# Attention denominators in row quadrants of one bank, inverses spread over heads by matrix products, two operations moved to other engines

## The edit

The denominators of a half are made by eight products instead of sixteen, each with 32 stationary columns (a table of heads, zero beyond 16) and 128 tokens moving, so that tile t lies in rows 32t to 32t+31 of one bank, heads down and tokens across. The reciprocals are taken of that 128x128 block. ScalarE's spreading and the eight transposes are replaced by eight products of 16 rows, which spread each head's inverse over its 16 output rows, tile t into a bank of its own; ScalarE then copies four blocks of 256 columns instead of two of 512. The first cast of the up weights moves from GpSimd to VectorE, and the store of the second half's third tile from SyncE's queue to ScalarE's. The banks are dealt anew, the lists of all engines are put in another order around these steps, and the runs of zero products of the attention stage become 3, 8, 3, 3 and 3 long, where there was one of 5.

```diff
-RT_BANK = ((6, 5), (6, 5))
+RT_BANK = ((0, 1, 4, 5), (0, 1, 3, 4))
-DEN_BANK = (5, 7)
+DEN_BANK = (6, 7)
-SC_BANK = ((0, 1, 2, 3), (1, 2, 3, 4), (0, 1, 2, 3), (0, 1, 2, 3), (0, 1, 2, 3), (0, 1, 2, 3), (0, 1, 2, 3), (0,
-    1, 2, 3))
+SC_BANK = ((0, 1, 4, 5), (0, 1, 4, 5), (0, 1, 4, 5), (0, 1, 4, 5), (0, 1, 4, 5), (0, 1, 4, 5), (0, 1, 4, 5), (0,
+    1, 3, 4))
...
-                for t in (2, 3):
-                    sp.wait_ge(res_done, b * N_DN + (6 + t))
-                    sp.dma_start(out_t[1, :, t], xr[:, 1, t]).then_inc(x_stored[1], 16)
+
+                sp.wait_ge(res_done, b * N_DN + 9)
+                sp.dma_start(out_t[1, :, 3], xr[:, 1, 3]).then_inc(x_stored[1], 16)
...
                 if split:
-                    up16(0)
+                    rest_of_constants()
...
-            def spread_inverse(b, h):
-
-                act.wait_ge(inverse_done, b * 2 + (h + 1))
-                nc.scalar.activation(inverse_rows.rearrange("p t (h d) -> p (t h) d", d=D),
-                                     inverse[:, :, :].rearrange("p t h -> p (t h)").unsqueeze(2).broadcast_to([P, T * H, D]),
-                                     ACT.Copy).then_inc(inverse_spread, 1)
-
-            def copy_rden(b, h, i):
-                act.wait_ge(rt_done, b * N_VP + (2 * h + i + 1))
+            def copy_rden(b, h, t):
+                act.wait_ge(rt_done, b * 2 + (h + 1))
                 if h:
 
-                    act.wait_ge(o_done, b * N_CH + (2 * i + 2))
-                nc.scalar.activation(rden[:, 2 * i:2 * i + 2].rearrange("p t f q -> p (t f q)"),
-                                     ps[:, RT_BANK[h][i], :], ACT.Copy).then_inc(rden_ready, 1)
+                    act.wait_ge(o_done, b * N_CH + (t + 1))
+                nc.scalar.activation(rden[:, t].rearrange("p f q -> p (f q)"), ps[:, RT_BANK[h][t], 0:E],
+                                     ACT.Copy).then_inc(rden_ready, 1)
 
...
+            def store_tile(b):
+                act.wait_ge(res_done, b * N_DN + 8)
+                act.dma_start(out_t[1, :, 2], xr[:, 1, 2]).then_inc(x_stored[1], 16)
 
...
                 dve.wait_ge(den_done, b * 2 + (h + 1))
                 if h:
-                    dve.wait_ge(inverse_spread, b * 2 + 1)
-                nc.vector.tensor_scalar(den[:, :], ps[:, DEN_BANK[h], 0:T * H], DEN_EPS, None, ALU.add).then_inc(den_taken, 1)
+                    dve.wait_ge(rt_done, b * 2 + 1)
+                nc.vector.tensor_scalar(den[:, :], ps[:, DEN_BANK[h], 0:P], DEN_EPS, None, ALU.add).then_inc(den_taken, 1)
                 own(den_taken, b * 2 + (h + 1))
-                nc.vector.reciprocal(inverse[:, :, :].rearrange("p t h -> p (t h)"), den[:, :]).then_inc(inverse_done, 1)
+                nc.vector.reciprocal(inverse[:, :], den[:, :]).then_inc(inverse_done, 1)
...
-                dve.wait_ge(rden_ready, b * N_VP + (n // 2 + 1))
+                dve.wait_ge(rden_ready, b * N_CH + (n + 1))
                 dve.wait_ge(pv_done, b * N_CH + (n + 1))
...
+                for f in range(KE):
+                    nc.vector.tensor_scalar(head_at[:, f:f + 1], row_no[:, QUAD - 1:QUAD], float(D),
+                                            float(-D - P * f), ALU.mult, ALU.add)
...
                                                     in1=head_end, op0=ALU.is_lt, op1=ALU.mult))
+                for f in range(KE):
+                    nc.vector.tensor_scalar(head_rows[:, f].rearrange("p (h d) -> p h d", d=D), head_base,
+                                            head_at[:, f:f + 1], None, ALU.is_equal)
+                    for v in range(2):
+                        at = H * v + (H // 2) * f
+                        nc.vector.tensor_copy(head_cols[:, f, at:at + H // 2], same_head[:, 0:P:D])
...
                 second_ln_apply(b)
+                if split:
+                    up16(0)
                 lo_of_xt(split, b, 1, 0)
...
@@ -1351,22 +1358,21 @@
             def denominators(b, h):
 
                 pe.wait_ge(z_done, b * 4 + (2 * h + 2))
-                for t in range(T):
-                    for f in range(KE):
-                        at = t * H + f * (H // 2)
-                        last = nc.tensor.matmul(ps[:, DEN_BANK[h], at:at + H // 2], z[:, f, t * P:t * P + P],
-                                                same_head[:, 0:P:D], start=(t == 0 and f == 0), stop=True,
+                for f in range(KE):
+                    for t in range(T):
+                        last = nc.tensor.matmul(ps[QUAD * t:QUAD * t + QUAD, DEN_BANK[h], 0:P], head_cols[:, f, :],
+                                                z[:, f, t * P:t * P + P], start=(f == 0), stop=(f == KE - 1),
                                                 skip_group_check=True)
                 last.then_inc(den_done, 1)
 
-            def transpose_inverse(b, h, i):
-
-                pe.wait_ge(inverse_spread, b * 2 + (h + 1))
-                for t in (2 * i, 2 * i + 1):
-                    for f in range(KE):
-                        col = (t % 2) * E + f * P
-                        last = nc.tensor.transpose(ps[:, RT_BANK[h][i], col:col + P],
-                                                   inverse_rows[:, t, f * P:f * P + P], ident[:, :])
+            def spread_inverses(b, h):
+
+                pe.wait_ge(inverse_done, b * 2 + (h + 1))
+                for f in range(KE):
+                    for t in range(T):
+                        rows = slice(QUAD * t, QUAD * t + H)
+                        last = nc.tensor.matmul(ps[:, RT_BANK[h][t], f * P:f * P + P], head_rows[rows, f, :],
+                                                inverse[rows, :], start=True, stop=True)
                 last.then_inc(rt_done, 1)
 
...
-                down(split, b, 8)
-                down(split, b, 9)
                 down(split, b, 10)
                 down(split, b, 11)
+                pe.wait_ge(silu_done, b * N_GU + 11)
+                project_qk(split, b, 0, 0)
+                pe.wait_ge(h_done, b * N_H + 11 + 2)
+                project_v(split, b, 0, 0)
+                pe.wait_ge(silu_done, b * N_GU + 12)
+                project_qk(split, b, 0, 1)
+                pe.wait_ge(h_done, b * N_H + 12 + 2)
+                project_v(split, b, 0, 1)
+                xt_read(split, b, 5)
+                project_qk(split, b, 0, 2)
+                xt_read(split, b, 6)
+                project_qk(split, b, 0, 3)
+                pe.wait_ge(res_done, b * N_DN + 3)
+                transpose_xn(b, 4, 0)
+                pe.wait_ge(res_done, b * N_DN + 4)
+                keep_clock(2, 3)
+                transpose_xn(b, 4, 1)
                 pe.wait_ge(lin_done, b * N_PROJ + 1)
+                keep_clock(6, 8)
                 transpose_k(b, 0, 0)
-                pe.wait_ge(h_done, b * N_H + 12 + 2)
+                xt_read(split, b, 7)
+                pe.wait_ge(v_done, b * N_VP + 2)
+                pe.wait_ge(lin_done, b * N_PROJ + 2)
+                score(b, 0)
+                pe.wait_ge(lin_done, b * N_PROJ + 3)
                 transpose_k(b, 0, 1)
-                pe.wait_ge(v_done, b * N_VP + 1)
-                pe.wait_ge(res_done, b * N_DN + 3)
-                pe.wait_ge(lin_done, b * N_PROJ + 3)
+                pe.wait_ge(lin_done, b * N_PROJ + 4)
+                project_qk(split, b, 1, 0)
                 pe.wait_ge(ktok_done, b * N_VP + 1)
-                keep_clock(0, 5)
-                score(b, 0)
-                denominators(b, 0)
-                pe.wait_ge(lin_done, b * N_PROJ + 4)
-                project_v(split, b, 0, 1)
-                pe.wait_ge(res_done, b * N_DN + 4)
-                transpose_xn(b, 4, 0)
+                project_qk(split, b, 1, 1)
+                pe.wait_ge(low_masked, b * N_CH + 1)
+                pe.wait_ge(high_masked, b * N_CH + 1)
+                score(b, 1)
+                xt_read(split, b, 8)
+                project_qk(split, b, 1, 2)
                 pe.wait_ge(ktok_done, b * N_VP + 2)
-                transpose_inverse(b, 0, 0)
-                pe.wait_ge(den_taken, b * 2 + 1)
-                transpose_inverse(b, 0, 1)
-                pe.wait_ge(v_done, b * N_VP + 2)
                 key_value_products(b, 0)
-                pe.wait_ge(rden_ready, b * N_VP + 1)
-                transpose_xn(b, 4, 1)
-                pe.wait_ge(low_masked, b * N_CH + 1)
+                pe.wait_ge(lin_done, b * N_PROJ + 5)
                 past_and_values(b, 0)
-                pe.wait_ge(high_masked, b * N_CH + 1)
-                xt_read(split, b, 7)
-                score(b, 1)
-                pe.wait_ge(ku_masked, b * 2 + 1)
-                project_qk(split, b, 1, 0)
-                xt_read(split, b, 8)
-                project_qk(split, b, 1, 1)
-                pe.wait_ge(o_done, b * N_CH + 1)
                 pe.wait_ge(low_masked, b * N_CH + 2)
                 pe.wait_ge(high_masked, b * N_CH + 2)
                 score(b, 2)
-                project_qk(split, b, 1, 2)
```

(144 more changed lines are left out.)

250 lines of the change are left out of this document (109 added, 141 removed).

## The computation

```python
def _L0_attn_ref(x, qkv_w, qkv_b, out_w, out_b):      # H = 16 heads, D = 16
    q, k, v = jnp.split(x @ qkv_w + qkv_b, 3, axis=-1)    # each to (b, H, l, D)
    q_prime, k_prime = elu(q) + 1.0, elu(k) + 1.0
    kv_cumsum = jnp.cumsum(jnp.einsum('bhld,bhle->bhlde', k_prime, v), axis=2)
    context = jnp.einsum('bhld,bhlde->bhle', q_prime, kv_cumsum)
    norm = jnp.einsum('bhld,bhld->bhl', q_prime, jnp.cumsum(k_prime, axis=2))
    output = context / (norm[..., None] + EPS)
    return output.transpose(0, 2, 1, 3).reshape(b, l, e) @ out_w + out_b

def _L0_ffn_ref(x, w_gate, w_up, w_down):             # 256 -> 768 -> 256, int weights / 127
    return (silu(x @ wg.T) * (x @ wu.T)) @ wd.T

x = x + 0.5 * _L0_ffn_ref(_layernorm(x), ...)
x = x + _L0_attn_ref(_layernorm(x), ...)
x = x + 0.5 * _L0_ffn_ref(_layernorm(x), ...)
```

## The kernel as it stood

| what | value |
|---|---|
| time, median of 3 runs | 140.42 us (140.30 to 141.08) |
| the profiled execution | 141.03 us, span 139.2 us |
| busy in the span: TensorE products | 128.6 us (92%) |
| VectorE | 109.9 us (79%) |
| ScalarE | 69.6 us (50%) |
| GpSimd | 55.0 us (40%) |
| chain that ended last | TensorE 82%, VectorE 8%, DMA 3% |
| spans of the 8 cores | 137.4 to 139.2 us, granted clock 0.991 to 0.998 |

### Its profile

One profiled execution on the slowest core, in us unless ns is written; L12 is line 12 of the kernel. 1 busy time (PEld: TensorE's weight loads), 2 busy tenths in 40 slices (PEclk: granted clock), 3 DMA queues, 4 the chain that ended last, 5 costly groups with the idle time before them and its releaser, 6 DMA issues.

```text
span 139.2 us, 3317 instructions; the slowest of 8 cores (137.4 to 139.2 us)
## 1 busy us (share of the span) xinstructions
PE 128.6 (92%) x1284; PEld 82.4 (59%) x1284; DVE 109.9 (79%) x248; ACT 69.6 (50%) x122; POOL 55.0 (40%) x78
## 2 busy tenths in 40 slices
PE   6939999999999999999999999999999999999920
PEld 2316458564656776774567688766755665556710
DVE  6695698889593899997999788997837879988730
ACT  4075854843799952343989130343443375435200
POOL 2010483938364543236244154113953453434000
PEclk9999999999999999999999999999999999999997
DMA  3989985000000000000000000000000000031031
GB/s 103 205 256 301 208 89 200 3 0 0 0 0 7 0 0 0 2 5 0 5 7 0 0 5 5 0 0 5 0 5 0 0 0 5 0 111 40 2 113 54
DMA packets 4836, 6.03 MB, mean 43 GB/s; under 512 B 464, under 2 KB 3792, under 8 KB 4816
## 3 DMA queue, kind: packets, MB, share of 16 engines
q1 hardware_dynamic: 4816, 5.77, 16.4%
HBM read 4.72 MB, written 1.05 MB: 41 GB/s over the span
## 4 chain that ended last, share of the span: by engine, by line
PE 82%; DVE 8%; DMA 3%; issue 1%; ACT 1%; POOL 1%; DVEq 0%; POOLq 0%
PE ps L1208 29%; PE ps L1298 15%; PE ps L1277 14%; PE ps L1395 6%; PE ps L1419 4%; PE ps L1226 4%; PE ps L1357 3%; DMA xr<-x 3%; PE ps L1413 2%; PE ps L1213 1%; PE ps L1347 1%; DVE stats L741 1%; PE ps L1381 1%; DVE scores L909 1%; DVE xn L725 1%
## 5 line engine op out<-in xcount | busy, mean ns | idle before, releaser
L376 POOL TENSOR_TENSOR hT<-h,hT 128x512 f16<-128x512 f32 x19 | 22.4, 1177 | 25.5 <-ACT hT L493 25.1
L486 ACT ACTIVATE silu<-ps 128x512 f32<-128x512 f32 x24 | 14.3, 595 | 19.9 <-PE ps L1277 17.5
L1277 PE MATMUL ps<-xT,wg 128*128 128x512 f16 x92 | 23.6, 379 | 0.0
L1208 PE MATMUL ps<-xT,wu 128*128 128x512 f16 x92 | 23.6, 379 | 0.0
L1298 PE MATMUL ps<-wd,hT 128*128 128x256 f16 x184 | 23.2, 273 | 0.0
L1298 PEld LDWEIGHTS ps<-wd,hT 128*128 128x128 f16 x184 | 17.8, 98 | 5.8 <-POOL hT L376 0.3
L830 DVE SCALAR_TENSOR_TENSOR h<-ps,silu 128x512 f32<-128x512 f32 x23 | 15.6, 685 | 3.5 <-ACT silu L486 1.4
L493 ACT ACTIVATE hT<-h 128x512 f16<-128x512 f32 x23 | 14.3, 625 | 3.9 <-DVE h L830 3.8
L1208 PEld LDWEIGHTS ps<-xT,wu 128*128 128x128 f16 x92 | 9.0, 98 | 9.1
L1277 PEld LDWEIGHTS ps<-xT,wg 128*128 128x128 f16 x92 | 8.8, 98 | 8.2 <-issue 0.4
L819 DVE TENSOR_TENSOR xT<-ps,xT 128x512 f16<-128x512 f32 x12 | 8.2, 690 | 5.2 <-ACT xT L479 5.2
(11 more groups left out here) (119 smaller groups left out, 211.5 us busy)
## 6 DMA issues: line engine op xcount, KB each, us to landing
xr<-x SPq DMA_DIRECT2D x4, 256.0 KB, 7.5
wg<-w_gate SPq DMA_DIRECT2D x3, 256.0 KB, 6.8
wu<-w_up SPq DMA_DIRECT2D x3, 256.0 KB, 7.0
wd<-w_down SPq DMA_DIRECT2D x1, 768.0 KB, 12.0
wqkv<-w_qkv SPq DMA_DIRECT2D x1, 768.0 KB, 13.8
out<-xr SPq DMA_DIRECT2D x3, 256.0 KB, 2.2
wo<-w_out SPq DMA_DIRECT2D x1, 256.0 KB, 13.7
out<-xr SPq DMA_DIRECT2D x2, 128.0 KB, 3.4
```

What stands on the lines that cost most here:

```text
L376: nc.gpsimd.tensor_tensor(hT16[:, s // KF, s % KF, 1, :], h32[:, n % 2, :], hT16[:, s // KF, s % KF, 0, :], ALU.subtract).then_inc(h_lo_do ...
L486: nc.scalar.activation(silu[:, n % 2, :], ps[:, GATE_BANK[n], :], ACT.Silu, scale=W_SCALE / XN_UP).then_inc(silu_done, 1)
L1208: last = nc.tensor.matmul(dst, stationary, moving, start=(i == 0), stop=(i == len(terms) - 1))
L1277: last = nc.tensor.matmul(ps[:, GATE_BANK[n], :], stationary, moving, start=(i == 0), stop=(i == len(terms) - 1))
```

## On the chip

Slower: a run takes 2.2% more time than it did.

The changed kernel took 143.74 us (median, 143.41 to 144.39) against 140.36 us: the ratio is 1.0216, with a 95% interval of 1.0173 to 1.0259. It is slower by 2.2%, where a gain of 0.9% was forecast.

A forecast was written before the change was run, and what follows sets the result against it. TensorE was taken to bound the attention stage, with VectorE close behind. 4.9 us saved less 3.7 for fillers leaves 1.2: 140.4 - 1.2 - 0.2 (start) - 0.1 (store) = 138.9, given as 139.1 us for new waits, range 137.5 to 141.0.

The forecast's parts named there:

- That shortening TensorE's list moves the end: Attention stage: TensorE is busy 10.00 us of 10, so a shorter list moves the end until VectorE (9.02) limits.
- The saving in TensorE's list: Denominators and transposes of both halves: 6.0 us removed, 1.1 us of new products added, net 4.9 us less.
- VectorE's wider reciprocals: Attention stage, VectorE: reciprocals grow from 64 to 128 columns, inside its slack of about 1 us in 10.
- That the new scaling is cheaper: Attention stage, TensorE: new denominator and spreading products cost 1.1 us where the old products and transposes took 6.0 us.
- The fillers: Attention stage, TensorE: zero products rise from 5 to 20, 15 more at 0.25 us add 3.7 us; no waits added.
- The new lists: Attention stage, reordered engine lists: fillers add 3.7 us, and new waits raise the forecast from 138.9 to 139.1 us.
- The way to the other side: First half's scaling between masks and fifth score, feed-forward products spent earlier: waits of 2 to 3 us, 141.6 us; slower 0.19.
- The start: Kernel start: without the cast on GpSimd the chain to the first transposes gets some 0.3 us back, counted as 0.2.
- The split last store: Kernel end: splitting the last store was counted as a gain of 0.1 us.

## Looking back

### Why the prediction was wrong

The main cause: what the change brings beside the new scaling, by TensorE's rows above all the new order of the lists with its zero products, costs 2.4 us (with the scaling taken out of both kernels the old one took 139.24 us, the changed one 141.65), and the new scaling, which was to win 4.9 us against that, wins nothing. All of the old scaling is worth only 1.4 us of the old kernel's time, and the new one adds about 2 us to the changed kernel: when TensorE has less to do from the first scores to the second feed-forward part, it waits for other engines there, mostly VectorE. From the first whole gate product to the last down product TensorE's products without zeros fell from 117.9 to 114.6 us, by 3.2; zeros and idle time rose from 2.1 to 8.2, by 6.1; and the kernel went from 140.4 to 143.7 us.

- **That shortening TensorE's list moves the end** is the step that failed: 4.9 us of gain were forecast from it, and none came. It was read from a window in which TensorE was busy for 10.00 us of 10 and VectorE for 9.02. But a busy TensorE says only that it had no gap, and the slack of 1 us in 10 is the most that a shorter list can win there. With denominators, reciprocals, spreading and copies all taken out, 5.7 us of TensorE's list, the old kernel won 1.4 us: TensorE's waits from the first scores to the second feed-forward part rose from 0.56 to 4.43 us, 3.45 of them ended by VectorE. With half of the masking of six chunks left out, the old kernel won 0.4 us and the changed one 1.7: the old one stood on TensorE's list, the changed one, for these 1.7 us, on VectorE's masks. The prediction said that VectorE is close behind and then counted the net gain in full all the same. The Trainium skill, "TensorEngine Tiling (Array Packing)", section Performance Considerations, says that tiling "speeds up TensorE but not PSUM evacuation". The trace agrees: TensorE's own work in that stretch fell from 42.3 to 38.5 us, VectorE's, about half of it masking out of PSUM, rose from 38.1 to 39.3.
- **The saving in TensorE's list**, put at 4.9 us, was 3.2. Records were taken for products: a float32 product shows as two records, so the sixteen records of the old denominators were eight products, and the new eight take 0.57 to 0.65 us, not 0.27; the spreading takes 0.65 to 0.73, not 0.3. VectorE's wider reciprocals, counted inside its slack, took 0.9 us more in sum (2.46 against 1.55).
- **That the new scaling is cheaper** was right in the new lists. Put back into the changed kernel, the old scaling made it some 3 us slower (147.13 us; 2.0 us from the first whole gate product to the last down product on the cores whose clock held).
- **The fillers**, the runs of zero products that keep TensorE's clock up, were put at 3.7 us and took 3.5. To count them whole and "add no waits" failed: 2.6 us of idle time came on top. Without them the cores whose clock held were 1.4 us faster, the others fell to a granted clock of 0.50 to 0.59 for some 4 us and were about 1 us slower than with them. Of the twenty, eleven stood in a wait and cost nothing; the other nine cost those 1.4 us.
- **The new lists** with their zeros were put at 3.9 us, 3.7 for the fillers and 0.2 for new waits. With the scaling out of both kernels the changed one was 2.4 us slower (141.65 against 139.24 us): all that the change brings beside the scaling, the zeros included. So this part was not put too low in sum, but its make-up was another: the first scores come 3.8 us later, counted from the first gate product, for 2.2 us of TensorE's work done earlier and 1.6 us more of zeros and waits, and most of the new waiting stands behind them.
- **The way to the other side**, waits of 2 to 3 us behind the first half's masks, spreading and copies, and in the place of the feed-forward products spent early, named two of the three places. Ahead of the first scores TensorE waits 0.53 and 2.02 us for VectorE when the zeros are left out, and between the masks and the fifth scores 0.33 and 0.57 us. The largest waits of the changed kernel, 0.69 and 0.98 us at the last masks, it did not name, so that the 2.6 us by which idle time grew lie within its 2 to 3 is luck. Its 141.6 us was still too low: it set the waits against a saving of 4.9 us where there were 3.2.
- **The start** (0.2 us) held: from the end of the first inverse root (`rstd`) to the first whole gate product the cores took 4.99 to 5.44 us before (mean 5.25) and 4.99 or 5.00 after. The small operation of 0.56 us from which it was read was that long on two of the eight cores only.
- **The split last store** (0.1 us) did not: from the last down product to the end of the span the cores took 6.0 us in the mean before and 6.2 after.

What stays open is which step of the new order costs the 2.4 us. Two were tried in the changed kernel and gave little or nothing: with the values projected behind the keys, the stretch from the first whole gate product to the last down product took 122.9 us on most cores, as in the changed kernel (122.7 to 122.9); with the second feed-forward part started ahead of the last masks it took 122.3 on cores whose clock held, but that edit brought a wait of 1.46 us of its own. A third rival was not tested: in the new order VectorE's operations run more often beside GpSimd's, and those that took longer so grew from 1.0 to 4.7 us in sum. The order of before around the first scores, with the down products behind the projections, was not tried together with the new scaling, nor was the new scaling in the old lists.

### What to carry to other kernels

Before costing what a change takes off the busiest engine, ask what the stage would take without the whole thing: a run with the scaling left out showed in one figure that 1.4 us was to be had in that order of the lists, not 5.7. An engine that shows 10.00 us of 10 with another at 9 can give back one tenth of that stretch at most, unless the other's work shrinks as well; here it was less, 1.75 us of a stage of 42.86 in which VectorE was busy for 38.12. And count zero products and idle time together, as the time for which TensorE has nothing to do; when that sum grows, the lists wait for something else.

### What the runs showed of the hardware beyond that

Without fillers, the same program on the same input sizes lost the clock on four of eight cores in one execution and not on the others: behind 0.53 and 2.02 us of idle time on TensorE, with four transposes between them and four behind, core 1 was granted 0.57 over the next 4 us, and the eight score products of one chunk took 2.06 us where they otherwise take 1.15.

One sum of VectorE, a query's two parts, took 1.72 us instead of 0.68 in the changed kernel, while GpSimd multiplied two tensors beside it (core 2, all engines; 1.71 or 1.72 on all eight cores):

```profile
61.27 1.27 POOL L365 TENSOR_TENSOR z<-qT,kcum 128x512 f32<-128x512 f32 x1 [2.94 <-DVE kcum L895]
61.37 1.72 DVE L876 TENSOR_TENSOR qT<-elu_e,elu_r 128x512 f32<-128x512 f32 x1 [0.18 <-ACT elu_e L510]
...
65.28 0.68 DVE L876 TENSOR_TENSOR qT<-elu_e,elu_r 128x512 f32<-128x512 f32 x1
```

It ends 0.55 us after GpSimd's operation, two masks follow behind it, and TensorE then waits 0.33 us for the second of them. The Trainium skill, "SBUF — State Buffer", section Who interferes with whom, says that a VectorE instruction with two SBUF inputs contends with a GpSimd instruction that reads SBUF; this pair of rows agrees. In the kernel before none of these sums took more than 0.76 us. It is not alone: on core 2 of the changed kernel six operations of VectorE, each beside one of GpSimd, took 4.7 us longer in sum than the shortest of their kind, on core 4 of the kernel before three of them 1.0 us. That is most of the 5.3 us by which VectorE is busy for longer; what it costs in time no run separates.
